# A fused four-stage kernel, stage 2: sums, square, evacuations and context pieces of the down stretch in another order

## The chip, the cores and the metric

One core of one Trainium2 chip runs the whole kernel. The metric is the device time in microseconds (us) of one launch. The engines are TensorE (PE, the matmuls; PEld is its weight load), VectorE (DVE), ScalarE (ACT), GpSimd (POOL) and SyncE (SP, which issues most of the loads); DMA is what the 16 transfer engines do. Each engine runs its own list of instructions strictly in order and waits on semaphores for the others.

## The reference

A block of a Flamingo kind on 2048 tokens of width 512, four residual steps. The cut below is what stage 2 of the kernel computes (the second line of the last four) and what it prepares for the last two.

```python
x = x + tanh(g_xattn[0]) * experts(layernorm(x), token_ids, ctx, ctx, ctx)
x = x + tanh(g_ffn[0]) * ffn_fp4(layernorm(x), ...)
x = x + tanh(g_xattn[1]) * bmm_fp8(layernorm(x), ctx)
x = x + tanh(g_ffn[1]) * ffn_ternary(layernorm(x), w_gate, w_up, w_down)

def ffn_fp4(x, ...):                   # I = 1408 hidden, groups of 128 inputs with a scale each
    gate, up = split(x @ dequant(gate_up).T)
    y = (silu(gate) * up) @ dequant(down).T
    return y / sqrt(mean(y * y, axis=-1) + EPS)

def quant_weight(w):                   # for w_gate, w_up, w_down (512 x 2048 each)
    scale = mean(abs(w)) + EPS
    return clip(round(w / scale), -1, 1), scale

def fp8(x):                            # for ctx: one scale for all of it
    scale = 448 / max(abs(x))
    return float8(clip(x * scale, -448, 448)) / scale
```

## The kernel before, in words

Stage 1 (the experts) fills the first 170 us or so, stages 3 and 4 run from about 548 us on; neither is touched. Stage 2 lies between them and works on the 16 token tiles of 128 as **four blocks of four tiles** (BLOCKS, BT). A block has two stretches.

The **hidden stretch** goes through F2 = 11 chunks f of 128 hidden units. For each, PE multiplies the normalised tokens by the gate and the up weights group by group (`product`, L1088 and L1089), ACT or DVE multiplies the partial sums by the ratio of two groups' scales (ACT `scale_gate` and `scale_up`, L976 and L981; DVE `scale_both`, L1217), ACT takes the silu (L989), DVE the product (`hidden`, L1225), POOL splits it in a high and a low part (L892, L894).

The **down stretch** multiplies by the down weights, tile by tile (`down`, L1129 to L1131, three matmuls for each f, 33 for a tile). Each tile's result goes through its root mean square: ACT squares and sums it (`square`, L1018), DVE makes the mean (`mean_square`, L1302), POOL raises it to the power -1/2 (`rms`, L898), DVE finishes the value, adds the tile to the residual and takes its statistics (`finish`, L1308 to L1318), POOL subtracts the tile's mean (`centre`, L904), DVE takes the largest absolute value (`reach`, L1322). Between these the next block's four tiles are made ready: DVE `normalise` (L1199), ACT `high` (L966), POOL `low` (L885), PE `transposes` (L1082), ACT `evacuate` (L971). PE starts the next block's first product (L1088) when all four are evacuated; of the last tile's down matmuls it does f = 0 to 6 in the down stretch and the rest between the next block's first products.

Beside this, stage 2 prepares the three ternary matrices, one in each of blocks 0, 1 and 2, and the fp8 context. Each matrix comes in eight pieces of 128x1024 (512 KB each) twice: once for the sum of absolute values (ACT `sum_part`, L1002, four in the hidden stretch, pieces 4 to 7 in the down stretch) and once for rounding. DVE adds the sums (`all_sums`, L1230), PE adds them over the partitions with a matmul by ones (L1168, placed inside the second tile's down matmuls), DVE makes the threshold (L1235, L1240). Then a piece is rounded by DVE (`round_piece`, L1252: it adds a large constant, the offset), ACT takes the offset off (`keep_signs`, L1009), DVE clamps to -1..1 (`clamp`, L1258). The buffer between them, `rounded`, has two places. The context needs its largest absolute value first (DVE `largest_part`, L1263, one for each of eight pieces, then `largest_of_lanes`, L1267 and L1269, and in block 1's hidden stretch `context_scale`). A context piece is then quantised by four DVE operations (`context`, L1292 to L1298), which use the same buffer `rounded`, and one POOL subtraction (L915), which frees it.

All pieces come through SLOTS2 = 5 slots by SP's loads, in the order of the list LOADS: a load waits until the piece that was in its slot five loads earlier has been read.

The order of the work is written out by hand on every engine, with semaphores that count steps; a few tables (LARGEST_IN_HIDDEN, LARGEST_BEFORE, LARGEST_AFTER, QUANTISED) say in which block and place the maxima and the context pieces are. Before the change: four maxima in block 0's hidden stretch after chunks 6 to 9, two before `mean_square` of tile 0, two at the block's end; context pieces 0 and 1 in block 1, 2 and 3 in block 2 (one before tile 0's `mean_square`, one at the block's end), and 4 to 7 in block 3's down stretch.

## Time and profile before

| | |
|---|---|
| median of 3 runs | 795.47 us (795.12 to 796.8) |
| the profiled execution | 796.98 us |
| its span in the trace | 795.0 us |
| mean granted PE clock | 0.936 of full |
| busy, share of the span | PE 83%, DVE 73%, ACT 64%, POOL 52% |
| first hidden product of blocks 1, 2, 3 | 271.53, 361.53, 452.75 us |
| ones-matmul for the sums, blocks 0, 1, 2 | 244.92, 335.59, 426.46 us |
| start of stage 4 | 548.33 us |

The profile is one execution, 1.98 us of which lie outside the span. A row of the timeline has a start, a duration, engine, line, operation, out<-in, and in brackets the idle time of the engine before it with the operation that ended it. A row of the windows has the stretch, its length, each engine's busy time with its number of instructions, the granted PE clock as a share of 2.4 GHz, the DMA share and GB/s.

### The profile page before, as it was taken

The numbers are of one execution on the slowest core, as the hardware profiler recorded it, in microseconds if no ns is written. First come the engines' busy times: TensorE is split into PE (matmuls) and PEld (weight loads), VectorE is DVE, ScalarE is ACT, GpSimd is POOL, SyncE is SP. The second block draws the span as 40 slices with busy tenths as digits, with TensorE's granted clock in tenths as the row PEclk, the third lists the DMA queues.
The fourth block names the chain that finished last, engine by engine and source line by source line (L and its number), as shares of the span: only waits on it lengthen the run. The fifth ranks groups of instructions, "written<-read, shape, count | busy, mean of one in ns | idle before, by whom it ended". The sixth has DMA issues, their size and how long they took to land. (4 is left out here: it accounts for less than half of the span.)

```text
span 795.0 us, 11662 instructions
## 1 busy us (share of the span) xinstructions
PE 659.9 (83%) x3443; PEld 300.2 (38%) x3443; DVE 580.8 (73%) x1046; ACT 507.4 (64%) x752; POOL 412.0 (52%) x518
## 2 busy tenths in 40 slices
PE   1589999738997699787997699783789999999997
PEld 0245555313343233333343234331344444444443
DVE  7788888335776676676666755574799999999974
ACT  5388877506965488556965578102478788787874
POOL 3445675434443155633654354453466767778640
PEclk9899999967998899897998799995999999999999
DMA  6466963159446611352206400001000000000001
GB/s 241 117 163 208 289 199 105 62 134 239 108 146 225 185 54 53 133 159 80 80 27 211 133 0 1 0 1 53 0 1 28 14 26 13 26 13 13 26 14 40
DMA packets 23654, 72.05 MB, mean 91 GB/s; under 512 B 3000, under 2 KB 4024, under 8 KB 22968
## 3 DMA queue, kind: packets, MB, share of 16 engines
q1 hardware_dynamic: 18136, 56.27, 22.6%
q0 software_dynamic: 5472, 15.21, 7.4%
q8 instruction: 24, 0.39, 0.2%
q14 instruction: 22, 0.18, 0.1%
HBM read 62.29 MB, written 9.18 MB: 90 GB/s over the span
## 5 line engine op out<-in xcount | busy, mean ns | idle before, releaser
L1088 PE MATMUL s_ps_gu<-s_xt,gu 128*128 128x512 f16 x352 | 137.9, 392 | 26.7 <-ACT s_xt L971 22.1
L1089 PE MATMUL s_ps_gu<-s_xt,gu 128*128 128x512 f16 x352 | 136.9, 389 | 0.0
L1217 DVE TENSOR_TENSOR s_ps_gu<-s_ps_gu,gu_ratio 128x1024 f32<-128x1024 f32 x44 | 54.2, 1231 | 57.4 <-PE s_ps_gu L1089 57.3
L1129 PE MATMUL s_ps_gu<-down_hi,s_hh 128*128 128x512 bf16 x176 | 71.4, 406 | 4.9 <-DVE resid L1314 4.9
L1088 PEld LDWEIGHTS s_ps_gu<-s_xt,gu 128*128 128x128 bf16 x352 | 34.8, 99 | 102.0 <-ACT s_xt L971 23.6
L976 ACT ACTIVATE s_ps_gu<-s_ps_gu,gu_ratio 128x512 f32<-128x512 f32 x88 | 58.2, 661 | 21.6 <-PE s_ps_gu L1089 21.6
L1130 PE MATMUL s_ps_gu<-down_lo,s_hh 128*128 128x512 bf16 x176 | 71.2, 405 | 0.0
L1131 PE MATMUL s_ps_gu<-down_hi,s_hl 128*128 128x512 bf16 x176 | 70.6, 401 | 0.0
L1742 PE MATMUL s_ps_g<-tern,s_xqt 128*128 128x512 fp8e4 x256 | 66.4, 382 | 1.0 <-ACT s_xqt L1658 0.9
L1742 PE MATMUL s_ps_u<-tern,s_xqt 128*128 128x512 fp8e4 x256 | 66.6, 383 | 0.0
L892 POOL CAST s_hh<-s_h 128x512 bf16<-128x512 f32 x44 | 27.8, 632 | 67.9 <-DVE s_h L1225 67.9
L981 ACT ACTIVATE s_ps_gu<-s_ps_gu,gu_ratio 128x512 f32<-128x512 f32 x88 | 58.3, 663 | 0.8 <-PE s_ps_gu L1089 0.8
L1787 PE MATMUL s_ps<-tern,s_hqt 128*128 128x512 fp8e4 x256 | 57.9, 379 | 0.7 <-issue 0.7
L894 POOL TENSOR_TENSOR s_hl<-s_h,s_hh 128x512 f16<-128x512 f32 x44 | 51.5, 1171 | 3.5
L1851 DVE SCALAR_TENSOR_TENSOR s_h<-s_ps_u,s_up_scale,s_sg 128x512 f32<-128x512 f32 x64 | 47.8, 749 | 7.2 <-PE s_ps_u L1742 2.5
L904 POOL TENSOR_SCALAR s_centred<-resid,x_mean_var 128x512 f32<-128x512 f32 x16 | 31.5, 1971 | 40.5 <-DVE x_mean_var L1318 40.5
L1089 PEld LDWEIGHTS s_ps_gu<-s_xt,gu 128*128 128x128 bf16 x352 | 35.1, 100 | 29.8 <-issue 2.7
L1619 ACT ACTIVATE s_sg<-s_ps_g,s_gate_scale 128x512 f32<-128x512 f32 x64 | 43.4, 678 | 4.5 <-PE s_ps_g L1742 2.9
L1979 DVE TENSOR_SCALAR s_hq<-s_h,s_h_abs 128x1024 f32<-128x1024 f32 x32 | 42.6, 1370 | 1.5
L1225 DVE SCALAR_TENSOR_TENSOR s_h<-s_ps_gu,gu_ratio,s_sg 128x512 f32<-128x512 f32 x44 | 32.9, 748 | 13.9 <-ACT s_sg L989 13.4
L1009 ACT ACTIVATE s_whole<-s_rounded,const 128x1024 bf16<-128x1024 f32 x24 | 27.6, 1148 | 23.0 <-DVE s_rounded L1252 22.3
L1856 DVE TENSOR_REDUCE s_h_abs<-s_h 128x1 f32<-128x1024 f32 x32 | 38.9, 1215 | 0.6
(281 smaller groups left out, 1603.2 us busy)
## 6 DMA issues: line engine op xcount, KB each, us to landing
stage<-staged SPq DMA_DIRECT2D x52, 512.0 KB, 4.2
s_last_slot<-staged SPq DMA_DIRECT2D x12, 512.0 KB, 4.5
tern<-packed SPq DMA_DIRECT2D x11, 512.0 KB
stage<-ctx_t SPq DMA_DIRECT2D x4, 1024.0 KB, 9.8
out<-resid SPq DMA_DIRECT2D x16, 256.0 KB, 2.0
resid<-x SPq DMA_DIRECT2D x3, 1024.0 KB, 12.7
resid<-rows_after_experts POOLq DMA_DIRECT2D x3, 1024.0 KB, 11.8
tern<-packed SPq DMA_DIRECT2D x8, 352.0 KB
```

The source lines that it names most:

```text
L894: pool.tensor_tensor(hl[:, f, :], h[:, n % HRING, :], hh[:, f, :], ALU.subtract).then_inc(hl_done, 1)
L976: act.activation(ps_g[:, f % BANKS, :], ps_g[:, f % BANKS, :], ACT.Copy, scale=core.gu_ratio[:, f, k:k + 1])\
L981: act.activation(ps_u[:, f % BANKS, :], ps_u[:, f % BANKS, :], ACT.Copy, scale=core.gu_ratio[:, F2 + f, k:k + 1])\
L1088: pe.matmul(bank, core.gu[:, cols], x_hi, start=(k == 0), stop=False, skip_group_check=True)
L1089: return pe.matmul(bank, core.gu[:, cols], x_lo, start=False, stop=True, skip_group_check=True)
L1129: pe.matmul(ps_y[t % 2], h_hi, core.down_hi[:, cols], start=(f == 0), stop=False)
L1130: pe.matmul(ps_y[t % 2], h_hi, core.down_lo[:, cols], start=False, stop=False)
L1131: mm = pe.matmul(ps_y[t % 2], h_lo, core.down_hi[:, cols], start=False, stop=(f == F2 - 1))
L1217: dve.tensor_tensor(ps_gu[:, f % BANKS], ps_gu[:, f % BANKS], ratio, ALU.mult).then_inc(scaled_by_dve, 1)
L1742: mm = pe.matmul(bank[c % 2][:], xqt[:, k, :], core.tern[:, matrix, k * I4 + c * D:k * I4 + (c + 1) * D], start=(k == 0), stop=(k == KT - 1))
L1787: mm = pe.matmul(ps_4[:], hqt[:, i // 8, (i % 8) * P:(i % 8 + 1) * P], core.tern[:, 2, i * D:(i + 1) * D], start=(i == 0), stop=(i == I4 / ...
L1851: dve.scalar_tensor_tensor(h[:, c, :], ps_u[c % 2][:], up_scale[:], sg[:, c % 2, :], ALU.mult, ALU.mult).then_inc(h_done, 1)
```

## The change

The down stretch is written in another order, and the context's work moves:

- All eight maxima are taken in block 0's hidden stretch, after chunks 3 to 10, and `largest_of_lanes` comes after the first two `normalise`. None is left in the down stretch.
- Context piece 0 is quantised in block 1 and piece 1 in block 2, each before `mean_square` of the first tile; none at a block's end. Pieces 2, 3 and 4 are quantised in block 3's hidden stretch after chunks 3, 6 and 9; pieces 5, 6 and 7 in its down stretch, each before `mean_square` of tiles 0, 1 and 2.
- POOL's subtraction of a context piece in blocks 1 and 2 comes after `rms`, `centre` and `low` of the first tile instead of before them.
- ACT: sums 6 and 7 come before the evacuation of the first tile; the offsets of rounded pieces (`keep_signs`) are spread anew, and the last evacuation comes before the last two of them instead of behind.
- PE: the ones-matmul comes after 7 chunks of the second tile's down matmuls, not 6 (LIMIT_AT). DVE: `normalise` of the last tile comes before the clamp of piece 2.

```diff
-LIMITS = (2, 9, 11)
-LARGEST_IN_HIDDEN = ((0, 1, 2, 3), (), (), ())
-LARGEST_BEFORE = ((4, 5), (), (), ())
-LARGEST_AFTER = ((6, 7), (), (), ())
-QUANTISED = (((), ()), ((0,), (1,)), ((2,), (3,)), ((4, 5), (6, 7)))
+LIMITS = (3, 9, 11)
+LIMIT_AT = 7
+LARGEST_IN_HIDDEN = (tuple(range(PIECES)), (), (), ())
+QUANTISED = (((), ()), ((), (0,)), ((), (1,)), ((2, 3, 4), (5, 6, 7)))
+QUANTISE_AT = ((), (), (), (3, 6, 9))
...
         LOADS += [("largest", CONTEXT, p) for p in LARGEST_IN_HIDDEN[b]]
-        LOADS += [("quantise", CONTEXT, p) for p in QUANTISED[b][0]]
+        LOADS += [("quantise", CONTEXT, p) for p in QUANTISED[b][0] + QUANTISED[b][1]]
         if b < BLOCKS - 1:
-            LOADS += [("sum", b, p) for p in range(EARLY_SUMS, PIECES)]
-        LOADS += [("largest", CONTEXT, p) for p in LARGEST_BEFORE[b]]
-        if b < BLOCKS - 1:
-            LOADS += [("round", b, p) for p in range(PIECES)]
-        LOADS += [("largest", CONTEXT, p) for p in LARGEST_AFTER[b]]
-        LOADS += [("quantise", CONTEXT, p) for p in QUANTISED[b][1]]
+            LOADS += [("sum", b, p) for p in range(EARLY_SUMS, PIECES)] + [("round", b, p) for p in range(PIECES)]
... POOL
                 hidden(b, f)
+                if f in QUANTISE_AT[b]:
+                    context(QUANTISED[b][0][QUANTISE_AT[b].index(f)])
             if not last:
                 low(b, 0)
                 low(b, 1)
-            for p in QUANTISED[b][0]:
-                context(p)
             for t in range(BT - 1):
                 rms(BT * b + t)
                 centre(BT * b + t)
                 if not last and t < 2:
                     low(b, t + 2)
-                if last:
-                    for p in QUANTISED[b][1][t:t + 1]:
-                        context(p)
-            if not last:
-                for p in QUANTISED[b][1]:
+                for p in QUANTISED[b][1][t:t + 1]:
                     context(p)
... ACT
             square(BT * b)
-            evacuate(b, 0)
             sum_part(b, 6)
             sum_part(b, 7)
+            evacuate(b, 0)
             high(b, 2)
-            for p in range(3):
-                keep_signs(b, p)
+            keep_signs(b, 0)
+            keep_signs(b, 1)
             square(BT * b + 1)
             evacuate(b, 1)
+            keep_signs(b, 2)
             high(b, 3)
-            for p in range(3, 6):
-                keep_signs(b, p)
+            keep_signs(b, 3)
+            keep_signs(b, 4)
             square(BT * b + 2)
             evacuate(b, 2)
-            for p in range(6, PIECES):
-                keep_signs(b, p)
+            keep_signs(b, 5)
             evacuate(b, 3)
+            keep_signs(b, 6)
+            keep_signs(b, 7)
... PE
-                down(b, 1, 0, 6)
+                down(b, 1, 0, LIMIT_AT)
                 pe.wait_ge(all_abs_done, b + 1)
                 pe.matmul(ps_limit[:, 0:1], core.ones[:], all_abs, start=True, stop=True).then_inc(limit_mm, 1)
-                down(b, 1, 6, F2)
+                down(b, 1, LIMIT_AT, F2)
... DVE
-                if f - BT - 2 in range(len(LARGEST_IN_HIDDEN[b])):
-                    largest_part(LARGEST_IN_HIDDEN[b][f - BT - 2])
+                if f >= F2 - len(LARGEST_IN_HIDDEN[b]):
+                    largest_part(LARGEST_IN_HIDDEN[b][f - F2 + len(LARGEST_IN_HIDDEN[b])])
+                if f in QUANTISE_AT[b]:
+                    context(b, QUANTISED[b][0][QUANTISE_AT[b].index(f)])
             if last:
-                for p in QUANTISED[b][0]:
-                    context(b, p)
                 for t in range(BT):
+                    for p in QUANTISED[b][1][t:t + 1]:
+                        context(b, p)
                     mean_square(BT * b + t)
                     finish(BT * b + t)
-                    for p in QUANTISED[b][1][t:t + 1]:
-                        context(b, p)
                     reach(BT * b + t)
                 continue
             normalise(b, 0)
             normalise(b, 1)
-            for p in LARGEST_BEFORE[b]:
-                largest_part(p)
-            for p in QUANTISED[b][0]:
+            for p in QUANTISED[b][1]:
                 context(b, p)
+            if b == 0:
+                largest_of_lanes()
...
+            normalise(b, 3)
             clamp(b, 2)
-            normalise(b, 3)
...
-            for p in LARGEST_AFTER[b]:
-                largest_part(p)
-            if b == 0:
-                largest_of_lanes()
-            for p in QUANTISED[b][1]:
-                context(b, p)
```

Three places show what the change moves. In the lists below the lines of the changed file are lower by 5 to 9 than those of the profile (`keep_signs` is L1000, `evacuate` L962, `square` L1009, `rms` L893, `centre` L899, `low` L880, POOL's context subtraction L910, `scale_both` L1210, `hidden` L1218, the context's four DVE operations L1284 to L1290, `mean_square` L1294, `finish` from L1300).

ACT at the end of a down stretch, from the third tile's preparation to the next block's first gate scaling (L976 before, L967 now). Before:

```order
L966 ACTIVATE s_xh<-s_sg 128x512
L1009 ACTIVATE s_whole<-s_rounded,const 128x1024 x3
L1018 ACTIVATE s_junk,s_single<-s_ps_gu 128x512
L971 ACTIVATE s_xt<-s_ps_t 128x8x128
L1009 ACTIVATE s_whole<-s_rounded,const 128x1024 x2
L971 ACTIVATE s_xt<-s_ps_t 128x8x128
L976 ACTIVATE s_ps_gu<-s_ps_gu,gu_ratio 128x512
```

With the change:

```order
L957 ACTIVATE s_xh<-s_sg 128x512
L1000 ACTIVATE s_whole<-s_rounded,const 128x1024 x2
L1009 ACTIVATE s_junk,s_single<-s_ps_gu 128x512
L962 ACTIVATE s_xt<-s_ps_t 128x8x128
L1000 ACTIVATE s_whole<-s_rounded,const 128x1024
L962 ACTIVATE s_xt<-s_ps_t 128x8x128
L1000 ACTIVATE s_whole<-s_rounded,const 128x1024 x2
L967 ACTIVATE s_ps_gu<-s_ps_gu,gu_ratio 128x512
```

The last evacuation now stands ahead of the last two offsets, and each square has one offset fewer ahead of it.

POOL at the start of block 1's down stretch. Before:

```order
L885 TENSOR_TENSOR s_xl<-s_sg,s_xh 128x512 x2
L915 TENSOR_TENSOR stage<-s_rounded 128x1024
L898 TENSOR_TENSOR s_single<-s_single,neg_half 128x1
L904 TENSOR_SCALAR s_centred<-resid,x_mean_var 128x512
L885 TENSOR_TENSOR s_xl<-s_sg,s_xh 128x512
```

With the change:

```order
L880 TENSOR_TENSOR s_xl<-s_sg,s_xh 128x512 x2
L893 TENSOR_TENSOR s_single<-s_single,neg_half 128x1
L899 TENSOR_SCALAR s_centred<-resid,x_mean_var 128x512
L880 TENSOR_TENSOR s_xl<-s_sg,s_xh 128x512
L910 TENSOR_TENSOR stage<-s_rounded 128x1024
```

The context's subtraction stood ahead of the first tile's power; it now stands behind the power, the tile's centring and the third tile's low part.

DVE in block 3, around one of the three context pieces of the hidden stretch (chunks 3 and 4), where before only the two hidden operations of each chunk stood:

```order
L1210 TENSOR_TENSOR s_ps_gu<-s_ps_gu,gu_ratio 128x1024
L1218 SCALAR_TENSOR_TENSOR s_h<-s_ps_gu,gu_ratio,s_sg 128x512
L1284 TENSOR_SCALAR s_rounded<-stage,c_scale 128x1024
L1286 TENSOR_SCALAR s_rounded<-s_rounded 128x1024
L1288 TENSOR_SCALAR s_rounded<-s_rounded 128x1024
L1290 SCALAR_TENSOR_TENSOR s_rounded<-s_rounded 128x1024
L1210 TENSOR_TENSOR s_ps_gu<-s_ps_gu,gu_ratio 128x1024
```

The next chunk's scaling, for which PE waits, has the piece's four operations ahead of it.

## Rows read from the trace of the kernel before

**Rows 1.** Waits of PE in stage 2: us in total, times, longest us

```profile
PE s_ps_gu L1088 <- ACT s_xt L971: 22.1, 3, 7.5
PE s_ps_gu L1168 <- DVE s_single L1230: 16.0, 3, 5.6
```

**Rows 2.** Windows: block 3's hidden stretch, behind a stall, one context piece

```profile
480.00:495.00 15.00, 15.00 (x70) 6.30 (x68) 7.56 (x8) 13.23 (x23) 7.87 (x10) 1.00 0.01 2
...
244.90:250.10 5.20, 5.18 (x14) 2.15 (x15) 4.41 (x8) 3.37 (x4) 2.88 (x2) 0.50 0.92 326
...
508.80:512.30 3.50, 3.50 (x17) 1.47 (x15) 3.33 (x5) 0.00 (x0) 0.00 (x0) 1.00 0.00 0
```

**Rows 3.** Timeline of SP, DVE and ACT, block 0 in stage 2

```profile
219.93 0.33 SPq L863 DMA_DIRECT2D stage<-staged  x1
...
221.56 1.21 DVE L1263 TENSOR_REDUCE s_part_max<-stage 128x1 f32<-128x1024 f32 x1
...
238.23 0.19 ACT L1018 ACTIVATION_READ_ACCUMULATOR s_junk<-s_ps_gu 128x1 f32 x1
...
239.89 1.22 DVE L1263 TENSOR_REDUCE s_part_max<-stage 128x1 f32<-128x1024 f32 x1 [4.16 <-DMA stage<-staged]
...
272.60 0.66 ACT L976 ACTIVATE s_ps_gu<-s_ps_gu,gu_ratio 128x512 f32<-128x512 f32 x1 [1.12 <-PE s_ps_gu L1089]
...
276.21 1.23 DVE L1217 TENSOR_TENSOR s_ps_gu<-s_ps_gu,gu_ratio 128x1024 f32<-128x1024 f32 x1 [2.14 <-PE s_ps_gu L1089]
```

**Rows 4.** Loads issued one behind the other, 173.62 to 175.42: first and fifth

```profile
stage<-staged SPq DMA_DIRECT2D x1, 512.0 KB, 3.5
...
s_last_slot<-staged SPq DMA_DIRECT2D x1, 512.0 KB, 6.8
```

**Rows 5.** Waits of DVE, down stretch of block 0, then of block 1

```profile
DVE s_single L1302 <- ACT s_junk L1018: 2.9, 2, 1.8
...
DVE s_single L1308 <- POOL s_single L898: 4.3, 3, 2.9
DVE s_single L1302 <- ACT s_junk L1018: 2.3, 2, 1.1
```

**Rows 6.** Timeline of POOL, DVE and ACT, block 1's down stretch

```profile
329.61 2.35 POOL L915 TENSOR_TENSOR stage<-s_rounded 128x1024 bf16<-128x1024 f32 x1 [2.62 <-DVE s_rounded L1298]
...
334.98 1.85 POOL L904 TENSOR_SCALAR s_centred<-resid,x_mean_var 128x512 f32<-128x512 f32 x1 [2.53 <-DVE x_mean_var L1318]
336.81 1.62 POOL L885 TENSOR_TENSOR s_xl<-s_sg,s_xh 128x512 f16<-128x512 f32 x1
...
336.66 0.75 DVE L1252 TENSOR_SCALAR s_rounded<-stage,s_w_inverse 128x1024 f32<-128x1024 f32 x1
...
357.57 1.15 ACT L1009 ACTIVATE s_whole<-s_rounded,const 128x1024 bf16<-128x1024 f32 x1 [4.06 <-DVE s_rounded L1252]
...
360.47 1.00 ACT L971 ACTIVATE s_xt<-s_ps_t 128x1024 f16<-128x1024 f16 x1
362.60 0.66 ACT L976 ACTIVATE s_ps_gu<-s_ps_gu,gu_ratio 128x512 f32<-128x512 f32 x1 [1.13 <-PE s_ps_gu L1089]
...
367.27 1.23 DVE L1217 TENSOR_TENSOR s_ps_gu<-s_ps_gu,gu_ratio 128x1024 f32<-128x1024 f32 x1 [2.61 <-PE s_ps_gu L1089]
```

**Rows 7.** Timeline of DVE, block 3

```profile
481.36 1.23 DVE L1217 TENSOR_TENSOR s_ps_gu<-s_ps_gu,gu_ratio 128x1024 f32<-128x1024 f32 x1 [1.64 <-PE s_ps_gu L1089]
...
501.00 0.75 DVE L1225 SCALAR_TENSOR_TENSOR s_h<-s_ps_gu,gu_ratio,s_sg 128x512 f32<-128x512 f32 x1 [3.64 <-ACT s_sg L989]
501.67 0.74 DVE L1292 TENSOR_SCALAR s_rounded<-stage,c_scale 128x1024 f32<-128x1024 f32 x1
...
505.02 1.22 DVE L1298 SCALAR_TENSOR_TENSOR s_rounded<-s_rounded 128x1024 f32<-128x1024 f32 x1
...
515.29 0.22 DVE L1308 SCALAR_TENSOR_TENSOR s_single<-s_single 128x1 f32<-128x1 f32 x1 [2.88 <-POOL s_single L898]
...
542.03 0.18 DVE L1318 BATCH_NORM_AGGREGATE x_mean_var<-s_out_stats 128x2 f32<-128x6 f32 x1
```

More of the change, by code:

```diff
@@ L1248, in round_piece @@
                 dve.wait_ge(whole_done, n - 1)
-            quantised_before = sum(len(first) for first, _ in QUANTISED[:b + 1]) + sum(len(last) for _, last in QUANTISED[:b])
+            quantised_before = sum(len(first) + len(then) for first, then in QUANTISED[:b + 1])
             if quantised_before:
@@ L1267, in largest_of_lanes @@
             dve.tensor_reduce(lane_max[:], part_max[:], AX.X, ALU.max).then_inc(limit_done, 1)
-            dve.wait_ge(limit_done, LIMITS[0] + 1)
+            dve.wait_ge(limit_done, 1)
             dve.tensor_scalar(diag[:], core.ident_bf[:], lane_max[:], None, ALU.mult).then_inc(diag_done, 1)
@@ L1273, in context_scale @@
             largest = ps_t[:, 0, 0].rearrange("p k t -> p (k t)").bitcast(F32)[:, 0:P]
-            n = LIMITS[0] + 1
+            n = LIMITS[0]
             dve.wait_ge(limit_mm, 2)
@@ L1286, in context @@
             piece = landed(dve, ("quantise", CONTEXT, p))
-            dve.wait_ge(limit_done, LIMITS[0] + 5)
+            dve.wait_ge(limit_done, LIMITS[0] + 4)
             if p > 0:
                 dve.wait_ge(piece_quantised, p)
-            rounds = PIECES * min(b + (p in QUANTISED[b][1]), BLOCKS - 1)
-            dve.wait_ge(whole_done, rounds)
+            dve.wait_ge(whole_done, PIECES * b)
             dve.tensor_scalar(scaled, piece, core.c_scale[:], FP8_MAX, ALU.mult, ALU.min).then_inc(piece_left, 1)
```

## The prediction

> **What bounds the kernel now.** I read the waits of PE first, then windows for its clock, then the timelines of the engines it waits for. In stage 2 PE stands still twice in each of blocks 0 to 2 [rows 1]: before the ones-matmul, 16.0 us in three waits (the longest 5.6), and before the next block's first product, 22.1 us in three (the longest 7.5). Both ends are a chain of DVE, ACT and POOL: the weight matrix cannot be rounded before the sums are added, eight roundings, offsets and clamps pass through a buffer of two places, and ACT's next block begins behind the last offset. So between the two stalls PE has slack, and what counts is when that chain starts and how many holes it has.
>
> The windows show what a stall costs beyond itself [rows 2]. In block 3's hidden stretch PE runs 70 matmuls in 15.00 us at clock 1.00, 0.214 each, with no hole. Behind block 0's stall the clock is 0.50 (1.2 GHz): 14 matmuls in 5.18 us, 0.37 each. This is behind PE's slack after the ones-matmul, but in front of the next block's first chunk it is on the path.
>
> The sum is made against the profiled execution, 796.98 us (795.0 of it span), 1.51 above the median of 795.47; the same saving is taken off the median at the end.
>
> **Block 0.** Eight maxima now stand in the hidden stretch. Those at chunks 3 to 6 read pieces landed long before. The one after chunk 7 needs piece 4, whose slot is freed by sum 3: the load at that place in the queue was issued at 219.93 [rows 3]. A load takes 3.5 [rows 4], so it lands at 223.4. DVE started a maximum there at 221.56 before [rows 3]: +1.9 on the hidden stretch. One maximum more (1.2) stands ahead of the normalisations' successors: the last one follows chunk 10. Gone from ahead of the first tile's mean are DVE's wait of 4.16 for a load and the two maxima at 1.22. That mean then waits for ACT's square, which had ended at 238.4 (238.23 + 0.19) while the mean began at 241.1, behind the maximum that started at 239.89 [rows 3]. New: 238.4 + 1.9 + 1.2 = 241.5, +0.4, call it +0.5 for the rounding's start. Behind it the means of tiles 1 and 2 waited 2.9 for squares that stood behind three offsets [rows 5]; each square now has one offset fewer ahead, and all of it should go: −2.9 + 0.5 = −2.4 at the last offset. Next, between that offset and ACT's first scaling lay the last evacuation and PE's first products, 1.0 [rows 6] and 1.12 idle [rows 3], which overlap by 0.1: 2.0. With the evacuation ahead of the last two offsets the scaling follows at once: −2.0 more. Last, DVE's first scaling came 276.21 − 272.60 = 3.61 after ACT's first [rows 3], made of two scalings of 0.66 and PE's matmuls at 0.37 [rows 2]; with PE started earlier (and back at 0.214) it is 1.32 + 0.43 + 0.2 = 1.95: −1.65. Sum for block 0: **−6.1**.
>
> **Blocks 1 and 2.** The first tile's power waited behind the context subtraction of 2.35 on POOL [rows 6]; DVE's wait for powers is 4.3 in three, the longest 2.9, the others therefore 0.7 [rows 5]. Moved behind it: 2.9 − 0.7 = −2.2 for the first tile, the ones-matmul and PE's stall there (5.6 − 2.2 − 3 × 0.214 = 2.8, the three being the chunk that LIMIT_AT moves ahead). But the rounding must wait until the subtraction has freed the buffer, and that is now queued behind centring (1.85) and low part (1.62) [rows 6]: the centring begins at 334.98 − 2.2 = 332.8, then 332.8 + 1.85 + 1.62 + 2.35 = 338.6 against the first rounding at 336.66: **+2.0**. So this part of the edit trades a wait for a longer one. The means of tiles 1 and 2 waited 2.3 for squares [rows 5], gone as in block 0: the last offset moves by 2.0 − 2.3 = −0.3. The evacuation (1.0) fits into ACT's idle 4.06 before offset 6 [rows 6], −2.0 for the first scaling as in block 0; and DVE's scaling came 367.27 − 362.60 = 4.67 behind it [rows 6], now 1.95: −2.7. Sum **−5.0** for block 1, and −5.0 for block 2, whose waits repeat block 1's (they are the second and third of [rows 1]). PE doesn't take over: from the ones-matmul it has 12 + 33 + 21 matmuls, 14.1 us at 0.214, while the rounding chain runs from 338.6 to the scaling at about 360.3. The context piece that stood at each block's end disappears; it lay beside PE's first products, so nothing is booked for it.
>
> **Block 3.** Here the change adds. A piece beside POOL's split takes 506.24 − 501.67 = 4.57 on DVE (505.02 + 1.22 is the end) [rows 7]. In the hidden stretch DVE idles 1.64 a chunk before its scaling [rows 7], and PE, which has 8 matmuls (1.7) in hand against the scaling's 1.23, takes another 0.5. So pieces 2 and 3 cost 4.57 − 1.64 − 0.5 = 2.4 each; piece 4, after chunk 9, meets the idle 3.64 before the last chunk's product [rows 7]: 0.9. Together +5.7. In the down stretch one piece instead of two stands ahead of tile 0, and the subtraction behind the power: the power's user starts at 506.24 + 0.15 + 0.7 = 507.1, not 515.29 (−8.2) [rows 7]. But then each tile's chain is serial: centring 1.85, subtraction 2.35, the next piece 3.4 (four DVE operations alone, the window at 508.8 [rows 2]), mean and power 0.85, finishing 2.5 (POOL's idle before the centring [rows 6]) make 11.0. From 507.1 + 2.4 = 509.5: 520.5, 531.5, and the last tile, with a subtraction but no piece ahead, 7.3 later: 538.8, against 542.2 [rows 7]: −3.4. Sum **+2.3**.
>
> **Total:** −6.1 − 5.0 − 5.0 + 2.3 = −13.8; 796.98 − 13.8 = 783.2 for the profiled execution, and on the median 795.47 − 13.8 = **781.7 us**.
>
> **A rule against the trace.** [Rows 4] show five loads issued one behind the other from 173.62 to 175.42: the first landed 3.5 after its issue, the fifth 6.8, so each is done in its turn. That is why 1.9 is booked for piece 4, although four more loads follow it at once (the slots of chunks 3 to 6's maxima are free by then). The Trainium skill, "DMA: Bandwidth & Descriptors", section "Issuing engines are not separate DMA queues", says that transfers run on the same 16 engines and interleave, whichever engine started them; by it a load would share those engines with the four behind it and end late, as in rival 5. The rows speak against that for loads that SP issues in a row.
>
> **Rivals.**
> 1. *The clock stays down.* The ones-matmul's stalls become shorter (5.6 to 2.8) but do not vanish, and of the boundary's 7.5 only the 3 to 4 go by which the last evacuation (at 360.47, ACT's idle time before offset 6 ending at 357.57 [rows 6]) comes earlier. [Rows 2] show half clock behind a stall of 5; behind stalls of 3 to 4 they show nothing. If the next block's first chunks still run at half clock, 13 matmuls at 0.2 more are 2.7 a block, the −1.65 and −2.7 terms vanish: 781.7 + 3 × 2.7 = 789.8. Chance 0.18.
> 2. *More is gained.* POOL's centring ran 1.85 beside DVE's work and low 1.62; if the buffer is free sooner (the +2.0 falls away twice) and hidden pieces cost half (−2.4): 781.7 − 6.4 = 775.3. Chance 0.14.
> 3. *Slower.* The three context pieces in block 3's hidden stretch are paid in full and each opens a PE stall of 4.5 that halves the clock: 3 × (4.57 + 2.7) = 21.8 − 3.4 = +18.4, against −16.1 from blocks 0 to 2: +2.3, 797.8. It decides from the point where DVE's 1.64 idle is no slack because PE itself waits for the scaling; that PE has no hole in that stretch [rows 2] speaks against. Chance 0.05.
> 4. *Not what it says.* The squares, freed of an offset, wait for PE instead (tile 1's down matmuls at 1.2 GHz), so the −2.9 and −2.3 stay and the last offset moves by +0.5 and +2.0: +7.5, 789.2. Chance 0.10.
> 5. *Five loads share the engines.* Piece 4 then lands with the fifth, at 219.93 + 1.8 + 6.8 = 228.5 instead of 223.4, and the hidden stretch of block 0 is 5.1 longer: 786.8. [Rows 4] speak against it. Chance 0.04.
> 6. *Nothing to measure.* Gains and losses cancel to within 0.2% (1.6 us, about what a measurement of this kernel can tell from no change), with two of the rivals 1 to 4 at once: 0.03.
>
> **How the numbers follow.** The forecast itself has what is left, 0.46, with 778 to 785 as its own range (bounds: the scaling's distance 1.95 or as it was, hidden pieces 1.5 to 3). Rivals 1, 4 and 5 lie within 790, rival 2 at 775.3; 775 to 790 leaves out only the slow end and the tie. Faster 0.92, within 0.2% 0.03, slower 0.05.
>
> **What would show it.** Right: no DMA wait before block 0's first mean; PE's waits on L1230 down to under 3.5 each; POOL's context subtraction behind `low`, and the first rounding of blocks 1 and 2 some 6 us behind tile 0's statistics; ACT's scaling directly behind the last offset, DVE's first scaling 2 us later; in block 3 two PE stalls of some 2.4 in the hidden stretch, tiles 11 us apart in the down stretch. Wrong: half clock in the first chunk of blocks 1 to 3, squares still waited for, or PE stalls of 4 us and more in block 3.

## The result and the profile after

The changed kernel takes 785.86 us in the median of 4 runs (782.97 to 787.83) beside 795.92 for the kernel before: ratio 0.987, 95% interval 0.9836 to 0.9905. In a second measurement, on another chip and beside later experiments, the ratio was 0.9851 (0.9837 to 0.9864). The forecast was 781.7 in a range of 775 to 790: the sign and the range hold, the gain is 10 us where 13.8 were forecast. The profiled execution has a span of 784.4 us, against 795.0.

Times of one stage, from VectorE's first scaling of a block (L1217 before, L1210 after) to that of the next, and for block 3 to the last tile's statistics, read from the two timelines:

| | before | after | difference | forecast |
|---|---|---|---|---|
| up to the first scaling of block 1 | 276.21 | 271.10 | −5.1 | −6.1 |
| block 1 | 91.06 | 84.97 | −6.1 | −5.0 |
| block 2 | 91.69 | 85.47 | −6.2 | −5.0 |
| block 3 | 83.07 | 89.33 | +6.3 | +2.3 |
| the rest | 252.97 | 253.53 | +0.6 | 0 |

The way to block 1 came 1.0 short of its forecast, blocks 1 and 2 gained 2.3 more than forecast between them, and block 3 gave back 4 us more.

The waits of PE in stage 2 after the change (us in total, times, longest), which answer to [rows 1]:

```profile
PE s_ps_gu L1081 <- DVE s_ps_gu L1210: 8.5, 5, 2.5
PE s_ps_gu L1081 <- ACT s_ps_gu L967: 8.1, 5, 3.3
PE s_ps_gu L1081 <- ACT s_xt L962: 6.6, 3, 2.6
PE s_ps_gu L1161 <- DVE s_single L1223: 6.6, 3, 2.7
```

The two waits that bounded the kernel before are down from 22.1 and 16.0 to 6.6 each, but the first of them has split. Of the 8.1 us for ScalarE's scalings (second row) 7.7 stand at the three block boundaries (3.34, 1.92 and 2.46): PE has done the next block's first product early and then waits for ScalarE's first scaling, which comes behind the last two offsets. So the boundaries still cost PE 14.3 us, from 22.1. Of the 8.5 for VectorE's scalings (first row; 2.2 before) 7.2 are three stalls inside the hidden stretches, one in block 0 and two in block 3. There the maxima and the hidden context pieces cost time.

Block 0's timeline after the change, which answers to [rows 3]:

```profile
223.78 1.22 DVE L1256 TENSOR_REDUCE s_part_max<-stage 128x1 f32<-128x1024 f32 x1 [2.17 <-DMA stage<-staged]
...
226.20 0.39 PE L1081 MATMUL s_ps_gu<-s_xt,gu 128*128 128x512 f16 x1 [2.50 <-DVE s_ps_gu L1210]
...
242.81 0.15 DVE L1294 TENSOR_SCALAR s_single<-s_single 128x1 f32<-128x1 f32 x1 [3.41 <-ACT s_junk L1009]
...
251.91 0.15 DVE L1294 TENSOR_SCALAR s_single<-s_single 128x1 f32<-128x1 f32 x1
...
268.05 1.15 ACT L1000 ACTIVATE s_whole<-s_rounded,const 128x1024 bf16<-128x1024 f32 x1 [0.70 <-DVE s_rounded L1245]
...
269.11 0.64 ACT L967 ACTIVATE s_ps_gu<-s_ps_gu,gu_ratio 128x512 f32<-128x512 f32 x1
...
269.81 0.39 PE L1081 MATMUL s_ps_gu<-s_xt,gu 128*128 128x512 f16 x1 [3.34 <-ACT s_ps_gu L967]
...
271.10 1.23 DVE L1210 TENSOR_TENSOR s_ps_gu<-s_ps_gu,gu_ratio 128x1024 f32<-128x1024 f32 x1 [1.17 <-PE s_ps_gu L1082]
```

The maximum behind chunk 7 waits for its load as forecast (223.8, forecast 223.4), and PE stands 2.50 behind it. The second tile's mean has no idle time before it; the last offset, the first scaling (269.11) and VectorE's scaling (1.99 later) follow each other as forecast.

Block 1 after the change, POOL, DVE and ACT, which answers to [rows 6]:

```profile
329.46 1.15 POOL L880 TENSOR_TENSOR s_xl<-s_sg,s_xh 128x512 f16<-128x512 f32 x1
330.58 2.34 POOL L910 TENSOR_TENSOR stage<-s_rounded 128x1024 bf16<-128x1024 f32 x1
...
333.05 0.75 DVE L1245 TENSOR_SCALAR s_rounded<-stage,s_w_inverse 128x1024 f32<-128x1024 f32 x1 [4.03 <-POOL stage L910]
...
336.89 0.14 DVE L1294 TENSOR_SCALAR s_single<-s_single 128x1 f32<-128x1 f32 x1
...
354.08 0.64 ACT L967 ACTIVATE s_ps_gu<-s_ps_gu,gu_ratio 128x512 f32<-128x512 f32 x1
...
356.07 1.23 DVE L1210 TENSOR_TENSOR s_ps_gu<-s_ps_gu,gu_ratio 128x1024 f32<-128x1024 f32 x1 [1.17 <-PE s_ps_gu L1082]
```

The first rounding waits 4.03 for POOL's subtraction, which stands behind the low part: the trade that the prediction named. Against the block's first scaling it starts 1.5 later than before (61.95 against 60.45; forecast 2.0).

Block 3's first two scalings before the change:

```profile
458.96 1.23 DVE L1217 TENSOR_TENSOR s_ps_gu<-s_ps_gu,gu_ratio 128x1024 f32<-128x1024 f32 x1 [3.07 <-PE s_ps_gu L1089]
...
464.05 1.21 DVE L1217 TENSOR_TENSOR s_ps_gu<-s_ps_gu,gu_ratio 128x1024 f32<-128x1024 f32 x1
```

Block 3 after the change: the hidden stretch on DVE and PE, with the piece behind chunk 3, the start of the down stretch and the last tile's statistics; this answers to [rows 7]:

```profile
441.54 1.23 DVE L1210 TENSOR_TENSOR s_ps_gu<-s_ps_gu,gu_ratio 128x1024 f32<-128x1024 f32 x1 [1.87 <-PE s_ps_gu L1082]
...
447.91 1.21 DVE L1210 TENSOR_TENSOR s_ps_gu<-s_ps_gu,gu_ratio 128x1024 f32<-128x1024 f32 x1
...
458.16 1.23 DVE L1210 TENSOR_TENSOR s_ps_gu<-s_ps_gu,gu_ratio 128x1024 f32<-128x1024 f32 x1 [1.64 <-PE s_ps_gu L1082]
...
459.97 0.74 DVE L1284 TENSOR_SCALAR s_rounded<-stage,c_scale 128x1024 f32<-128x1024 f32 x1
...
464.47 1.22 DVE L1210 TENSOR_TENSOR s_ps_gu<-s_ps_gu,gu_ratio 128x1024 f32<-128x1024 f32 x1
...
465.75 0.50 PE L1081 MATMUL s_ps_gu<-s_xt,gu 128*128 128x512 f16 x1 [2.37 <-DVE s_ps_gu L1210]
...
469.34 1.23 DVE L1210 TENSOR_TENSOR s_ps_gu<-s_ps_gu,gu_ratio 128x1024 f32<-128x1024 f32 x1 [3.00 <-PE s_ps_gu L1082]
472.90 1.23 DVE L1210 TENSOR_TENSOR s_ps_gu<-s_ps_gu,gu_ratio 128x1024 f32<-128x1024 f32 x1 [1.56 <-PE s_ps_gu L1082]
...
479.21 1.22 DVE L1210 TENSOR_TENSOR s_ps_gu<-s_ps_gu,gu_ratio 128x1024 f32<-128x1024 f32 x1
...
480.49 0.39 PE L1081 MATMUL s_ps_gu<-s_xt,gu 128*128 128x512 f16 x1 [2.37 <-DVE s_ps_gu L1210]
...
482.50 1.23 DVE L1210 TENSOR_TENSOR s_ps_gu<-s_ps_gu,gu_ratio 128x1024 f32<-128x1024 f32 x1 [1.41 <-PE s_ps_gu L1082]
...
492.42 2.35 POOL L910 TENSOR_TENSOR stage<-s_rounded 128x1024 bf16<-128x1024 f32 x1 [1.89 <-DVE s_rounded L1290]
...
494.97 0.90 DVE L1284 TENSOR_SCALAR s_rounded<-stage,c_scale 128x1024 f32<-128x1024 f32 x1 [1.97 <-POOL stage L910]
...
530.87 0.18 DVE L1310 BATCH_NORM_AGGREGATE x_mean_var<-s_out_stats 128x2 f32<-128x6 f32 x1
```

The first chunk takes 6.37, where it took 5.09 before. A later chunk is 3.53 long (481.36 to 484.89 before, and so from chunk 3 on). With the piece behind chunk 3 it is 464.47 − 458.16 = 6.31, +2.78, and the next is 4.87, +1.34; with the piece behind chunk 6 it is 479.21 − 472.90 = 6.31 again, and the next only 3.29. Both times PE stood 2.37. The windows at the start of block 3 and behind the two stalls say what differs (stretch, length, busy time of PE, PEld, DVE, ACT, POOL, granted clock, DMA share, GB/s):

```profile
440.00:445.00 5.00, 5.00 (x13) 1.77 (x12) 1.39 (x2) 0.87 (x4) 0.01 (x1) 0.50 0.20 79
465.70:470.00 4.30, 4.25 (x12) 1.62 (x13) 1.30 (x2) 1.52 (x3) 2.98 (x3) 0.60 0.00 0
480.50:485.00 4.50, 4.50 (x21) 2.04 (x22) 2.47 (x3) 3.21 (x6) 3.48 (x4) 1.00 0.00 0
```

At the start of the block the granted clock is 0.50. Behind the first stall PE did 12 matmuls in 4.25 us at a mean clock of 0.60, behind the second, of the same length, 21 in 4.50 at 1.00. The row at 494.97 of the timeline shows a wait that the prediction did not have: the first piece of the down stretch waits 1.97 for the subtraction of the hidden piece before it.

### The profile page after: what moved, and what is told of

It reads as the page before. It is cut to its first block and busy times, and to the rows that moved or that the text cites. A ratio compares the mean times of both kernels' runs of the same rounds, so it can differ in the third digit from the quotient of the medians.

```text
span 784.4 us, 11616 instructions
## 1 busy us (share of the span) xinstructions
PE 653.8 (83%) x3397; PEld 298.2 (38%) x3443; DVE 580.9 (74%) x1046; ACT 506.6 (65%) x752; POOL 412.2 (53%) x518
## 5 line engine op out<-in xcount | busy, mean ns | idle before, releaser
L1210 DVE TENSOR_TENSOR s_ps_gu<-s_ps_gu,gu_ratio 128x1024 f32<-128x1024 f32 x44 | 54.1, 1230 | 49.6 <-PE s_ps_gu L1082 49.5
L967 ACT ACTIVATE s_ps_gu<-s_ps_gu,gu_ratio 128x512 f32<-128x512 f32 x88 | 58.1, 660 | 24.9 <-PE s_ps_gu L1082 24.9
L1123 PE MATMUL s_ps_gu<-down_lo,s_hh 128*128 128x512 bf16 x173 | 67.6, 391 | 0.4
L1122 PE MATMUL s_ps_gu<-down_hi,s_hh 128*128 128x512 bf16 x168 | 65.5, 390 | 2.6 <-POOL s_hl L889 2.0
L1124 PE MATMUL s_ps_gu<-down_hi,s_hl 128*128 128x512 bf16 x172 | 67.4, 392 | 0.2
L899 POOL TENSOR_SCALAR s_centred<-resid,x_mean_var 128x512 f32<-128x512 f32 x16 | 30.2, 1891 | 40.5 <-DVE x_mean_var L1310 40.5
L1000 ACT ACTIVATE s_whole<-s_rounded,const 128x1024 bf16<-128x1024 f32 x24 | 27.5, 1147 | 26.1 <-DVE s_rounded L1245 25.8
L1218 DVE SCALAR_TENSOR_TENSOR s_h<-s_ps_gu,gu_ratio,s_sg 128x512 f32<-128x512 f32 x44 | 32.9, 748 | 10.9 <-ACT s_sg L980 10.3
L980 ACT ACTIVATE s_sg<-s_ps_gu,gu_ratio 128x512 f32<-128x512 f32 x44 | 30.3, 688 | 15.0 <-PE s_ps_gu L1082 13.4
```

Of the source, the lines that this page charges most:

```text
L967: act.activation(ps_g[:, f % BANKS, :], ps_g[:, f % BANKS, :], ACT.Copy, scale=core.gu_ratio[:, f, k:k + 1])\
L1122: pe.matmul(ps_y[t % 2], h_hi, core.down_hi[:, cols], start=(f == 0), stop=False)
L1123: pe.matmul(ps_y[t % 2], h_hi, core.down_lo[:, cols], start=False, stop=False)
L1124: mm = pe.matmul(ps_y[t % 2], h_lo, core.down_hi[:, cols], start=False, stop=(f == F2 - 1))
L1210: dve.tensor_tensor(ps_gu[:, f % BANKS], ps_gu[:, f % BANKS], ratio, ALU.mult).then_inc(scaled_by_dve, 1)
```

## The experiments

Theory after the result: (1) ScalarE's new list carries the gain; (2) the maxima in block 0 and the context pieces in block 3 cost more than booked, because four operations in a row, or a load, in front of TensorE's scaling open a stall, and half clocks sometimes follow; (3) the place of POOL's subtraction costs 4 us of waiting in blocks 1 and 2. The rivals say that the moved maxima and pieces carry the gain, or that contention of VectorE and POOL, not the order, is the cost. All ratios are to the kernel before on the same chip.

**The old order of ScalarE in the changed kernel.**

```diff
-            sum_part(b, 6)
-            sum_part(b, 7)
             evacuate(b, 0)
+            sum_part(b, 6)
+            sum_part(b, 7)
...
-            keep_signs(b, 5)
+            keep_signs(b, 6)
+            keep_signs(b, 7)
             evacuate(b, 3)
-            keep_signs(b, 6)
-            keep_signs(b, 7)
```

(with the offsets 0 to 2 and 3 to 5 in one go each, as before)

> The changed kernel with ScalarE's order of the kernel before (evacuation of tile 0 ahead of sums 6 and 7, three offsets ahead of each square, last evacuation behind the last two offsets); everything else as changed. My theory: this order carries the gain of blocks 0 to 2. VectorE's waits for the squares of tiles 1 and 2 come back (0.0 now, 2.9 us in block 0 and 2.3 in blocks 1 and 2 before), the first scaling stands 2.0 us behind the last offset again, and VectorE's first scaling 3.6 to 4.7 us behind ScalarE's instead of 2.0: +5 to +6.5 us a block, 800 to 804 us, not faster than before. Rival: the moved maxima, context pieces and POOL's order carry it; then +2 us or less, 786 to 788.

804.83 us, ratio 1.0096 (1.0078 to 1.0115): slower than the kernel before, and just above the expected 800 to 804. Blocks 1 and 2 take 92.4 and 92.2 us, against 85.0 and 85.5. In block 1's down stretch the squares are waited for again, as in [rows 5]:

```profile
DVE s_rounded L1243 <- POOL stage L910: 4.0, 1, 4.0
DVE s_single L1292 <- ACT s_junk L1009: 2.3, 2, 1.2
```

The list is worth some 19 us in this kernel (ratio 1.0096 against 0.9851 for the changed kernel), and without it the rest of the edit is a loss. The three moves in the list (sums, offsets, last evacuation) were not run one by one: how the gain divides among them is read from the traces alone.

**ScalarE's new order alone, in the kernel before** (the same lines of `act`, the other way round; tables, POOL, PE and DVE as before).

> The kernel before with nothing but ScalarE's new order of the down stretch. My theory, after the run with the old order in the changed kernel (+18 us): this one list carries the whole gain, and the rest of the edit costs as much as it brings. Waits for squares of tiles 1 and 2 gone (2.9 and 2.3), first scaling at the last offset (-2.0), VectorE's first scaling bound by the context piece at the block's end (about 4 us behind the last offset instead of 6.7): -4.5 to -5 us a block, -13 to -15 in all, 781 to 784 us, as good as or better than the whole change. Rival: without the moved context pieces the piece at the block's end takes the place of the evacuation, and the gain is -2 to -2.5 us a block: 788 to 790.

784.86 us, ratio 0.9857 (0.9843 to 0.9871), where the whole change has 0.9851 (0.9837 to 0.9864): the same. The gain is 11 us where 13 to 15 were expected; that the list alone does as well as the whole change came as expected. Stage by stage: 272.74 up to block 1, then 88.20, 86.82 and 83.34. So the rest of the edit brings 1.6, 3.2 and 1.4 in the first three stages and costs 6.0 in block 3, nothing in sum. Most of what it brings in block 1 is seen at the block's end in this kernel:

```profile
356.82 0.64 ACT L976 ACTIVATE s_ps_gu<-s_ps_gu,gu_ratio 128x512 f32<-128x512 f32 x1
...
357.56 0.75 DVE L1294 TENSOR_SCALAR s_rounded<-stage,c_scale 128x1024 f32<-128x1024 f32 x1
...
360.94 1.23 DVE L1219 TENSOR_TENSOR s_ps_gu<-s_ps_gu,gu_ratio 128x1024 f32<-128x1024 f32 x1
```

ACT's first scaling is early, but the context piece at the block's end now holds up VectorE's, without idle time, to 4.1 us behind it instead of 2.0. The prediction had booked nothing for that piece; with the evacuation out of the way it is the next bound.

**POOL's subtraction, three other places.** In the changed kernel it stands behind `rms`, `centre` and `low`. First ahead of `rms` again:

```diff
+                if not last:
+                    for p in QUANTISED[b][1][t:t + 1]:
+                        context(p)
                 rms(BT * b + t)
                 centre(BT * b + t)
```

> The changed kernel with POOL's context subtraction of blocks 1 and 2 ahead of the first tile's power again, as before. My theory: the power comes 2.2 us later (TensorE's wait before the ones-matmul 2.7 to 4.9), but the first rounding no longer waits 4.0 us for the buffer and starts 1.5 us earlier: -1.5 us in each of two blocks, 783 us. Rival: the wait of 4.9 brings the 1.2 GHz clock back behind the ones-matmul, the square of tile 1 is late again, and the gain is lost or turned: 786 to 789.

784.84 us, ratio 0.9848 (0.9835 to 0.9862): no difference from the changed kernel's 0.9851. The rounding does start 1.5 earlier in block 1 (60.47 behind the first scaling), but PE waits 5.0 before the ones-matmul, the granted clock behind it is 0.50 for 5 us (328 to 333; 0.64 at this place in the changed kernel), the square of tile 1 is waited for 1.2, and the last offset ends at 83.17, against 83.07. That is the rival's mechanism; its time, 786 to 789, was too long.

Between `rms` and `centre`:

```diff
                 rms(BT * b + t)
+                if not last:
+                    for p in QUANTISED[b][1][t:t + 1]:
+                        context(p)
                 centre(BT * b + t)
```

> The changed kernel with POOL's context subtraction of blocks 1 and 2 between the first tile's power and its centring, where POOL idles 2.53 us for VectorE. My theory: the buffer is free when the threshold is known, the first rounding's wait of 4.03 us goes, centring and low part are not delayed, TensorE's wait before the ones-matmul stays at 2.7: -3.5 to -4 us in each of two blocks, 778 to 779 us. Rival: the subtraction slows VectorE's finishing of the tile beside it by its whole length, or the squares of tiles 1 and 2 are waited for as soon as the roundings come earlier: then -2 us or less in all, 784 to 786.

783.83 us, ratio 0.984 (0.9824 to 0.9857): at most a small gain, and TensorE's wait at the ones-matmul is 4.8, not 2.7. The theory, 778 to 779, missed. POOL and DVE of block 1 in this kernel:

```profile
325.26 2.35 POOL L910 TENSOR_TENSOR stage<-s_rounded 128x1024 bf16<-128x1024 f32 x1
...
325.33 2.29 DVE L1304 SCALAR_TENSOR_TENSOR s_single<-s_single 128x1 f32<-128x1 f32 x1 [0.66 <-POOL s_single L893]
327.66 0.15 DVE L1306 TENSOR_SCALAR s_single<-s_single 128x1 f32<-128x1 f32 x1
```

An operation on 128x1 elements with both inputs in SBUF, which takes 0.22 elsewhere, takes 2.29, until the subtraction that started 0.07 before it ends. The Trainium skill, "SBUF — State Buffer", section "Who interferes with whom", says that a VectorE instruction with two SBUF inputs contends with a GpSimd instruction that reads SBUF, and that the later one waits for all of the earlier; the row agrees.

So behind the small operations (a wait on the last of them):

```diff
                 rms(BT * b + t)
+                if not last:
+                    for p in QUANTISED[b][1][t:t + 1]:
+                        pool.wait_ge(coef_done, BT * b + t + 1)
+                        context(p)
                 centre(BT * b + t)
```

> The changed kernel with POOL's context subtraction of blocks 1 and 2 behind the first tile's power and behind a wait for VectorE's last 128x1 operation of the tile's root mean square, ahead of the centring. In the run with the subtraction directly behind the power the first of these small operations took 2.29 us instead of 0.22, as long as the subtraction. My theory: the two engines exclude each other there, and behind the small operations the subtraction lies beside operations that read one operand from SBUF; the threshold is not delayed (TensorE's wait stays at 2.7), the first rounding starts 3 to 4 us earlier: -2 to -3.5 us in each of two blocks, 779 to 782 us. Rival: the big addition or the normalisation beside it is held up by the same 2.3 us: no gain, 783 to 786.

780.42 us, ratio 0.98 (0.9778 to 0.9822): some 4 us better than the changed kernel. The subtraction now lies beside the large addition, which reads PSUM and one SBUF tensor; both take their usual time:

```profile
323.45 0.75 DVE L1311 SCALAR_TENSOR_TENSOR resid<-s_ps_gu,s_single,resid 128x512 f32<-128x512 f32 x1
...
323.49 2.35 POOL L910 TENSOR_TENSOR stage<-s_rounded 128x1024 bf16<-128x1024 f32 x1 [0.78 <-DVE s_single L1309]
...
325.06 1.25 DVE L1197 TENSOR_SCALAR s_sg<-resid,s_mean_var,s_rs 128x512 f32<-128x512 f32 x1
```

Only the normalisation is stretched, from 0.71 to 1.25. The first rounding has no wait left and block 1 takes 82.3 us (85.0 as changed); in block 2 (84.9, from 85.5) a square is waited for 1.2, which takes most of it back.

**The maxima of block 0 one chunk later.**

```diff
+LARGEST_AT = (3, 4, 5, 6, 8, 9)
...
-                if f >= F2 - len(LARGEST_IN_HIDDEN[b]):
-                    largest_part(LARGEST_IN_HIDDEN[b][f - F2 + len(LARGEST_IN_HIDDEN[b])])
+                if b == 0 and f in LARGEST_AT:
+                    largest_part(LARGEST_AT.index(f))
...
             if b == 0:
+                for p in range(len(LARGEST_AT), PIECES):
+                    largest_part(p)
                 largest_of_lanes()
```

> The changed kernel with the maxima of block 0 one chunk later: pieces 4 and 5 after chunks 8 and 9, none after chunk 7, pieces 6 and 7 behind the first two normalisations, where VectorE waits 3.41 us for a square. My theory: the 2.17 us wait for the load of piece 4 held back the scaling that TensorE needs (its stall of 2.50 us), and the half clock behind that stall cost another 1.7: all 3.9 us of the hidden stretch's delay go, and 0.5 to 1 for the maximum ahead of the normalisations: first mean of block 0 back to 239 us, -4 us, 781 to 782 us. Rival: only the 2.2 us of the load come back, or the load of the last pieces holds up the first mean instead as it did before (4.16 us): 784 to 786.

782.69 us, ratio 0.9829 (0.981 to 0.9847), 2 us better than the changed kernel by the ratios, whose intervals overlap. The expected 4 us do not show in the median. The traces of block 0 are clearer: first scaling to last hidden product of block 0 takes 43.3 us here, 43.6 in the kernel before, and in the eight profiles that have the maxima as changed 45.6, 45.7 and six times 47.2 to 47.9. In the pair (+2.1, as much as the load's wait of 2.17) the granted clock between 225 and 231 us is 1.00; in the six it is 0.72 to 0.75, so about half of the time at 1.2 GHz, and that takes another 1.6 to 2.2. The first mean comes at 237.7, expected 239. In this profile the way to block 1 is 4.4 shorter than in the changed kernel's (266.72), and block 1 gives 1.3 back: its first chunk runs at clock 0.50.

**The hidden pieces of block 3 spread over three chunks each** (the third argument of `context` says which of its four operations are done).

```diff
+SPREAD = ((0, 1), (2,), (3,))
...
-                if f in QUANTISE_AT[b]:
-                    context(b, QUANTISED[b][0][QUANTISE_AT[b].index(f)])
+                for i, at in enumerate(QUANTISE_AT[b]):
+                    if at - 2 <= f <= at:
+                        context(b, QUANTISED[b][0][i], SPREAD[f - at + 2])
```

> The changed kernel with the four operations of each hidden context piece of block 3 spread over three chunks (two, one, one) instead of all four behind one chunk; pieces, places of POOL's subtraction and everything else as changed. My theory: a chunk has room for some 1.6 to 2.1 us of VectorE work before TensorE waits, so the hidden stretch of block 3 goes back from 50.7 us (first scaling to last hidden operation) to 42 to 44; half clocks there go too; -5 to -7 us, 779 to 781 us (ratio to the kernel before 0.979). Rival: what costs is not the row of four but the contention of VectorE with POOL and the subtraction ahead of the last chunk's split; then -2 us or less.

783.68 us, ratio 0.983 (0.9808 to 0.9851): 48.6 us for the hidden stretch, from 50.7, where 42 to 44 were expected. The trace shows a wait that the spreading made: the next piece begins at the next chunk, and its buffer is not free.

```profile
466.01 0.90 DVE L1286 TENSOR_SCALAR s_rounded<-s_last_slot,c_scale 128x1024 f32<-128x1024 f32 x1 [2.08 <-POOL stage L911]
466.94 1.52 DVE L1289 TENSOR_SCALAR s_rounded<-s_rounded 128x1024 int32<-128x1024 int32 x1
468.39 1.22 DVE L1211 TENSOR_TENSOR s_ps_gu<-s_ps_gu,gu_ratio 128x1024 f32<-128x1024 f32 x1
```

**The same in halves, with a free chunk between pieces** (`SPREAD = ((0, 1), (2, 3))`, chunks 2 and 3, 5 and 6, 8 and 9).

> The changed kernel with each hidden context piece of block 3 in two halves (two operations behind one chunk, two behind the next) and one chunk free between pieces: chunks 2 and 3, 5 and 6, 8 and 9. In the run that spread a piece over three chunks with no chunk between, the next piece's first operation waited 2.1, 1.5 and 1.0 us for POOL's subtraction of the piece before, ahead of TensorE's scaling. My theory: with a chunk between, that wait goes, no half fills more than the room of a chunk by over 0.5, and the hidden stretch of block 3 goes to 43 to 45 us (50.7 as changed, 48.6 spread without a gap, 42.0 before): ratio 0.978 to 0.981, 779 to 781 us. Rival: contention with POOL's split stretches each half to 2.3 us or more, some 0.5 us a chunk over six chunks, and half clocks remain: 46 to 48 us, ratio 0.983.

779.24 us, ratio 0.9774 (0.9759 to 0.9789), 6 us better than the changed kernel beside it. The hidden stretch takes 43.75 us, and PE's waits between first scaling and last product, 4.7 us as changed, are

```profile
PE s_ps_gu L1082 <- DVE s_ps_gu L1211: 0.8, 2, 0.6
```

The stretch took 42.0 before, so three pieces now cost 1.7, of which 1.3 is a first chunk at half clock (6.35, for 5.09 before). VectorE and POOL do the same work in this stretch as in the changed kernel, which took 7 us more, so contention alone does not account for that: the row of four operations, with the stalls and half clocks behind it, was the cost. The down stretch kept its 10.8 us a tile.

**All context pieces in hidden stretches.** With the later maxima, and first with pieces 0 and 1 in block 1, 2 and 3 in block 2 and 4 to 7 in block 3, without free chunks:

```diff
+STEPS_AT = (
+    {},
+    {5: ((0, (0, 1)),), 6: ((0, (2, 3)),), 8: ((1, (0, 1)),), 9: ((1, (2,)),), 10: ((1, (3,)),)},
...
-                if f in QUANTISE_AT[b]:
-                    context(b, QUANTISED[b][0][QUANTISE_AT[b].index(f)])
+                for p, steps in STEPS_AT[b].get(f, ()):
+                    context(b, p, steps)
```

> Changed kernel with the later maxima and with all eight context pieces in hidden stretches, their operations spread over two or three chunks each: 0 and 1 in block 1, 2 and 3 in block 2, 4 to 7 in block 3; none in a down stretch. My theory: the first mean of blocks 1 and 2 no longer stands behind a piece and the first rounding no longer waits for the buffer (-4 to -7 a block), block 3's down stretch goes from 10.8 us a tile to TensorE's 7.1 (-10), its hidden stretch costs 2 to 4 over the kernel before: 755 to 765 us. Rival: VectorE and POOL in the hidden stretches hold each other up, each chunk becomes 0.7 us or more longer and half clocks follow: 770 to 780.

769.64 us, ratio 0.9668 (0.9653 to 0.9684): a tile of block 3's down stretch takes 7.1 us, TensorE's time (33 matmuls at 0.214), but its hidden stretch 51.1, no shorter than with three pieces in a row. 755 to 765 us were expected, so the theory missed. Then with three pieces in blocks 2 and 3 each, in halves with a free chunk between:

> Later maxima and all context pieces in hidden stretches, in halves with a free chunk between pieces: 0 and 1 in block 1, 2 to 4 in block 2, 5 to 7 in block 3, none ending in a last chunk. In the run with all pieces hidden the hidden stretch of block 3 was 51.1 us, with waits of 3.7 us and less for the subtraction of the piece before, and POOL's last subtraction stood ahead of the low parts (block 2's ones-matmul 1.7 us later than block 1's). My theory: 51.1 goes to 44 to 46, block 2's delay goes, its third piece costs 1: -6 to -8 against that run's 769.6 us: 761 to 764, ratio 0.956 to 0.959. Rival: the pieces beside the token statistics of block 2's chunks 2 and 3 overfill them and half clocks follow: no gain over 0.967.

763.56 us, ratio 0.9581 (0.9567 to 0.9595): the fastest version, 33 us below the kernel before (796.59 beside it), and within the expected 761 to 764. Block 3's hidden stretch is 43.75 us and its tiles 7.1 apart; the statistics of the second and the fourth tile:

```profile
489.81 0.18 DVE L1321 BATCH_NORM_AGGREGATE x_mean_var<-s_out_stats 128x2 f32<-128x6 f32 x1
...
504.07 0.18 DVE L1321 BATCH_NORM_AGGREGATE x_mean_var<-s_out_stats 128x2 f32<-128x6 f32 x1
```

**The changed kernel again**, for a ratio beside the last two:

> The changed kernel itself, for its ratio on the same chip as the others. By the first measurement 0.987 (0.9836 to 0.9905); if ScalarE's order alone (0.9857 on the kernel before) carries the gain and the rest of the edit is worth nothing in sum, 0.985 to 0.988; if the rest of the edit brings something, below 0.984.

785.29 us, 0.9851 (0.9837 to 0.9864): the rest of the edit is worth nothing in sum beside ScalarE's list (0.9857).

## Why the prediction was right and where it was not

- **What bounds the kernel**: right. The two chains were the bound. PE's wait before the ones-matmul fell from 16.0 to 6.6, that at the boundaries from 22.1 to 14.3 (6.6 and, one product later, 7.7).
- **Squares, evacuation, scaling** (−2.9 or −2.3, −2.0, −1.65 or −2.7): right in mechanism and nearly in size. No mean of tile 1 or 2 waits for a square in blocks 0 to 2, the first scaling begins as the last offset ends (−2.1), VectorE's first scaling follows ScalarE's by 1.99 in blocks 0 and 1 and by 2.69 in block 2. Undone together, they turn the change into a loss; done alone, they give the whole gain. Rival 4 fell.
- **POOL's subtraction in blocks 1 and 2**: the power's wait, PE's stall (2.7, forecast 2.8) and the later rounding (+1.5, forecast +2.0) were right. That undoing it gains nothing, as a square is then waited for behind a longer stall, was not foreseen.
- **Block 0, "+1.9 on the hidden stretch"**: the load's wait was right (2.17); that PE then stands, and that half clock may follow, was left out. The term measured +2.0 to +2.2 in two profiles and +3.7 to +4.3 in six; here it made the first rounding 1.6 later, forecast 0.5.
- **Block 3 is the step that failed**, +6.3 for +2.3, by the size of its terms. "Together +5.7" for the hidden pieces measured 2.78, 2.78 and 0.77 less 0.24 behind the second piece, plus 1.34 of half clock behind the first: 7.4. "−8.2" for the start of the down stretch left out the 1.97 wait for the subtraction of piece 4: the buffer was checked for pieces within the down stretch, not from the hidden stretch into it. The start of the block at half clock took 1.3 (6.37 to the second scaling, 5.09 before). With it the hidden stretch cost 8.7 for the 5.7 forecast. From the last hidden product on, the power's user came 6.4 earlier instead of 8.2, and the tiles behind it took a little less than forecast (10.8 apart, forecast 11.0; the last one 6.9 behind the third, forecast 7.3 where its terms add up to 7.55), so the down stretch gave −2.4 for −3.4. Together +6.3.
- **The total**: errors cancel in it. In blocks 1 and 2 the later rounding cost 1.5 and not 2.0, and the squares gave some 2.8 and 3.1 and not 2.3; these 2.3 us in sum cover half of block 3's miss. That they fell on the other side is luck; without them the time would be some 788, near the slow end of the range.
- **Rivals**: rival 1 was underrated. Half clock behind the boundary took 1.3 of one block's first chunk in this profile, where the forecast had the clock back. In the second profile of the same kernel it took that in two blocks of three (6.36 for 5.09 in blocks 2 and 3). In the ten profiles that have both ScalarE's new list and other parts of the edit, the first chunk of blocks 1 to 3 takes 6.2 to 6.4 at 19 of 30 boundaries, 5.1 at nine and 5.6 to 5.7 at two. In the kernel before it takes 5.1 at all three: there the half clock (0.50 from 361.5 to 366 and from 452.7 to 457) fell mostly ahead of the first scaling (367.27 and 458.96). The price is 1.1 to 1.3 and not the rival's 2.7, as VectorE's first scaling stays 2.0 to 2.7 behind ScalarE's either way. The loads came in their turn (rival 5 fell); rival 3 had the right place, block 3, but not the size.
- The 0.6 us in the rest is not explained by a run; it lies inside what the 13 profiles show for that stretch, 252.8 to 254.3.

## What to carry to other kernels

Work that is moved into a gap must fit the gap of each step, not the sum of gaps: four operations of 4.5 us in all behind one chunk cost 2.8 us or more, in two halves behind two chunks they were nearly free. Where a buffer is handed on by another engine, look for its release at each seam of the schedule, and leave a step between users. And test each part of an edit alone: here one list of ScalarE's held all of the gain (11 us alone, 19 beside the rest of the edit: the parts do not simply add up), and a better place for the other parts was worth two times as much again.

## What the hardware showed

- A VectorE operation on 128x1 elements with both inputs in SBUF, begun 0.07 behind a POOL subtraction of 2.35, took 2.29 us instead of 0.22. One that read PSUM and one SBUF tensor took its usual 0.75 beside it. A wait that placed the subtraction behind the small operations gained 4 us.
- Two stalls of TensorE of 2.37 us in the same stretch: behind one the granted clock was 0.60 in the mean, behind the other 1.00. Such a stall (2.2 to 2.5 us) costs its own time, or 1.3 to 2.2 us more. The order of the program does not settle which: block 0 is the same in eight profiles and has the lower clock in six, and at the start of block 2 the same kernel had 1.00 in one execution (behind a stall of 1.92) and 0.50 in another (2.30).
